# A perceiver block on eight cores: the value weights' low part, the last maxima of the first half and the last key subtraction change places

### Which function is being tuned?

```python
x = x + xattn(layernorm(x), ctx, ctx, Wq, bq, Wk, bk, Wv, bv, Wo, bo)   # 64 queries, 1601 context rows, 16 heads of 16
x = x + attn(layernorm(x), ...)      # a global and a local attention over the 64 rows
x = x + ffn(layernorm(x), ...)       # top-1 of 8 experts

def xattn(q, k, v, ...):
    qh, kh, vh = split(q @ Wq + bq), split(k @ Wk + bk), split(v @ Wv + bv)
    attn = softmax(qh @ kh.T / sqrt(16))
    return merge(attn @ vh) @ Wo + bo
```

### Which lines change?

The list has value tile 9 alone ahead of the last maxima of the first half, and tiles 10, 11 and 12 behind them. VectorE subtracts the value weights' low part right after `split_lo(1)`, ahead of the `k_lo` of chunk 1, and leaves the last `k_lo`, ("K", 1, 3), until the last maxima of the first half and `row_max` are done. TensorE waits for 7 of the 8 `k_lo` before the first half's scores, and for all 8 before the second half's.

```diff
--- before.py
+++ after.py
@@ -110,8 +110,8 @@
     V = lambda *ts: [("V", t) for t in ts]
     M = lambda c, n: [("M", c, n)]
     order = [("X",), ("K", 0, 0), ("QP",), ("K", 1, 0)] + K(1) + M(0, 0) + V(0, 1) + M(1, 0) + V(2)
-    order += M(0, 1) + V(3, 4) + K(2) + M(1, 1) + V(5, 6, 7, 8) + M(0, 2) + K(3) + V(9, 10) + M(0, 3)
-    order += V(11, 12) + [("MB", 0)]
+    order += M(0, 1) + V(3, 4) + K(2) + M(1, 1) + V(5, 6, 7, 8) + M(0, 2) + K(3) + V(9) + M(0, 3)
+    order += V(10, 11, 12) + [("MB", 0)]
 
     late = [[("MH", n, f)] for n in (2, 3) for f in range(2)] + [[("MB", 1)]]
     for s in range(len(STEPS)):
@@ -480,7 +480,7 @@
                 pe.wait_ge(row_max_ready, c + 1)
                 if c == 0:
                     pe.wait_ge(identr_ready, 1)
-                    pe.wait_ge(klo_ready, DC * NCH)
+                    pe.wait_ge(klo_ready, DC * NCH - 1 + c)
                 for g in range(PAIRS):
                     ins = pe.matmul(mb_bank[c][:, g * P:(g + 1) * P], row_max[:, c, g:g + 1].to_broadcast([P, P]),
                                     ident_r[:], start=True, stop=True)
@@ -488,8 +488,9 @@
 
             def score(s):
                 c, p = STEPS[s]
+                if p == 0:
+                    pe.wait_ge(klo_ready, DC * NCH - 1 + c)
                 if s == 0:
-                    pe.wait_ge(klo_ready, DC * NCH)
                     pe.wait_ge(qbd_ready, 2 * DC)
                     pe.wait_ge(v_ready, NP)
                 elif s == 1:
@@ -912,10 +913,10 @@
 
             for item in ORDER:
                 if item[0] == "K":
-                    keep_k_lo(*item[1:])
+                    if item != ("K", 1, NCH - 1):
+                        keep_k_lo(*item[1:])
                     if item == ("K", 1, 0):
                         split_lo(1)
-                    elif item == ("K", 0, 1):
                         dve.wait_ge(vhi_ready, 1)
                         dve.tensor_tensor(w_lo[:, :, D:2 * D], wv[:], w_hi[:, :, D:2 * D].bitcast(F32),
                                           ALU.subtract).then_inc(vlo_ready, 1)
@@ -924,6 +925,8 @@
                 elif item[0] == "M":
                     for f in range(2):
                         keep_max(*item[1:], f)
+                    if item == ("M", 0, NCH - 1):
+                        keep_k_lo(1, NCH - 1)
                 elif item[0] == "MH":
                     keep_max(1, *item[1:])
                 elif item[0] == "S":
```

### What did one profiled run look like?

How to read it: one execution, slowest core, us unless ns; L and a number is a source line. 1 busy time by engine, 2 the same in 40 slices (tenths; PEclk the granted TensorE clock), 3 DMA queues, 4 the chain that set the end, 5 groups by cost and what they waited for, 6 DMA issues and landing times.

```text
span 93.5 us, 2465 instructions; the slowest of 8 cores (92.6 to 93.5 us)
## 1 busy us (share of the span) xinstructions
PE 85.0 (91%) x1044; PEld 57.8 (62%) x1044; DVE 42.1 (45%) x100; ACT 41.9 (45%) x93; POOL 36.7 (39%) x57
## 2 busy tenths in 40 slices
PE   5997787999999969899999999999989999999970
PEld 2334655879789859777778888753535363535420
DVE  0216457883679592044493080064522343225910
ACT  5220747704452664967537566603731272124020
POOL 3130095899700008998999980000400240012000
PEclk9999999999999999999999999999999999999999
DMA  1989999999700000000000000000000000000001
GB/s 33 192 224 320 261 262 291 371 372 308 266 28 0 0 0 0 7 0 7 0 7 4 7 4 7 0 0 7 0 0 0 0 4 0 7 0 0 0 0 28
DMA packets 3051, 7.05 MB, mean 75 GB/s; under 512 B 280, under 2 KB 1760, under 8 KB 2912
## 3 DMA queue, kind: packets, MB, share of 16 engines
q1 hardware_dynamic: 3040, 6.90, 24.9%
HBM read 6.83 MB, written 0.07 MB: 74 GB/s over the span
## 4 chain that ended last, share of the span: by engine, by line
PE 67%; DVE 13%; DMA 6%; ACT 5%; issue 2%; POOL 1%; SPq 1%; DVEq 0%
PE banks L508 11%; PE banks L459 9%; PE banks L533 7%; PE banks L445 7%; DMA wk<-wk_dram 6%; PE banks L473 5%; PE banks L407 4%; PE banks L684 4%; DVE maxima L898 3%; PE banks L518 3%; PE banks L667 2%; PE banks L656 2%; PE banks L620 2%; PE banks L485 1%; POOL ctx_lo L316 1%
## 5 line engine op out<-in xcount | busy, mean ns | idle before, releaser
L898 DVE TENSOR_REDUCE maxima<-banks 128x2 f32<-128x896 f32 (+2 forms) x16 | 15.3, 988 | 8.0 <-PE banks L473 8.0
L780 ACT ACTIVATE probs<-banks 128x1024 f32<-128x1024 f32 (+1 forms) x14 | 13.5, 963 | 7.6 <-PE banks L518 7.6
L407 PE MATMUL banks<-ident_b 128*128 128x512 bf16 x38 | 11.1, 382 | 0.0
L316 POOL TENSOR_TENSOR ctx_lo<-raw,ctx_hi 128x448 fp32r<-128x448 f32 (+2 forms) x6 | 6.0, 1020 | 8.9 <-ACT ctx_hi L718 8.9
L733 ACT ACTIVATE k_hi<-banks,const 128x448 fp32r<-128x448 f32 (+2 forms) x8 | 4.8, 596 | 9.7 <-PE banks L445 9.7
L533 PE MATMUL banks<-probs,v 128*17 128x64 f32 (+1 forms) x416 | 8.3, 220 | 0.3 <-ACT probs L780 0.3
L459 PE MATMUL banks<-w_hi,ctx_hi 128*128 128x256 f32 (+1 forms) x26 | 7.8, 300 | 0.6 <-DVE w_lo L920 0.6
L885 DVE SCALAR_TENSOR_TENSOR k_lo<-banks,const,k_hi 128x448 fp32r<-128x448 f32 (+2 forms) x8 | 5.1, 636 | 6.0 <-ACT k_hi L733 6.0
L533 PEld LDWEIGHTS banks<-probs,v 128*17 128x17 f32 (+1 forms) x416 | 6.1, 97 | 2.3 <-issue 1.3
L407 PE MATMUL banks<-warm 128*128 128x512 bf16 x19 | 6.6, 514 | 1.0 <-DVE warm L861 1.0
L459 PE MATMUL banks<-w_lo,ctx_hi 128*128 128x256 f32 (+1 forms) x26 | 7.3, 282 | 0.0
(11 more groups left out here) (174 smaller groups left out, 163.1 us busy)
## 6 DMA issues: line engine op xcount, KB each, us to landing
ew<-expert_w_dram SPq DMA_DIRECT2D x1, 2048.0 KB, 15.1
raw<-ctx_t_dram SPq DMA_DIRECT2D x2, 448.0 KB, 8.1
wo_pad<-wo_dram SPq DMA_DIRECT2D x1, 512.0 KB, 11.8
raw<-ctx_t_dram SPq DMA_DIRECT2D x1, 449.0 KB, 10.5
lqkv<-l_wqkv_dram SPq DMA_DIRECT2D x1, 384.0 KB, 10.9
raw<-ctx_t_dram SPq DMA_DIRECT2D x1, 256.0 KB, 4.3
wk<-wk_dram SPq DMA_DIRECT2D x1, 256.0 KB, 5.9
wq<-wq_dram SPq DMA_DIRECT2D x1, 256.0 KB, 6.3
```

The costliest lines, as they stand in the source:

```text
L316: pool.tensor_tensor(ctx_lo[:, e, c], raw_part(n)[1][:, e], ctx_hi[:, e, c].bitcast(F32), ALU.subtract).then_inc((lo0_ready, lo1_ready)[e], 1)
L407: pe.matmul(idle, what[:], what[:].unsqueeze(1).to_broadcast([P, 4, P]), start=True, stop=True)
L780: act.activation(probs[s % PR][0:r, :, 0:n].rearrange("p h t i q -> p h t (i q)"), s_bank[0:r, s % SC * 2:s % SC * 2 + 2, 0:n * HALF * NQ] ...
L898: dve.tensor_reduce(maxima[:, c, 2 * f:2 * f + 2, n], max_banks(c, n, f)[:, :, 0:width(n, real=True)], AX.X, ALU.max).then_inc(m_taken, 1)
```

### What were the times without the change?

| | |
|---|---|
| time, median of 3 runs | 95.52 us (95.27 to 95.52) |
| the profiled execution: its time / its span | 95.33 us / 93.5 us |
| spans of the 8 cores | 92.6 to 93.5 us |
| granted TensorE clock, mean by core | 0.992 to 1.0 |
| TensorE busy | 85.0 us (91%) |
| VectorE / ScalarE / GpSimd busy | 42.1 / 41.9 / 36.7 us |
| TensorE's waits for VectorE: `w_lo` at L459, `row_max` at L485 | 0.6 us once, 1.0 us in two |
| chain of waits, share of the span | PE 67%, DVE 13%, DMA 6%, ACT 5% |

### What happened to the run time?

The kernel now needs 1.2% less time.

The changed kernel takes 94.35 us (94.19 to 94.37, 4 runs) against 95.46 us (95.27 to 95.52, 4 runs) before: ratio 0.9881, 95% interval 0.9866 to 0.9897, so 1.11 us are gone. The kernel is faster. Of the executions of the kernel before that the experiments are compared with, one at 102.75 us is left out, in which two cores of one die were granted 0.83 of their clock.

What follows compares the result with a forecast made beforehand. The prediction took TensorE, fed in a fixed order and standing still only for VectorE, to bound the kernel. It summed 95.52 - 0.35 - 0.50 = 94.7 us, expected between 94.3 and 95.2 us.

Steps and rivals of the forecast that it cites:

- TensorE starts the value tiles 0.6 us sooner: Early, at TensorE's 0.59 us wait for the value weights' low part: first two value tiles start about 0.6 us earlier.
- only 0.35 us of it are kept: Early, at the next maxima: banks come free only as VectorE reduces; VectorE's own 0.33 us wait is saved, counted as 0.35.
- the 0.68 us subtraction fits into VectorE's idle time: Early, on VectorE: the 0.68 us subtraction fits into 1.24 us of idle time, and no VectorE work moves later.
- TensorE's 0.78 us wait for `row_max` vanishes: End of the projections: last maxima 0.7 us earlier, row_max ready at about 34.25, so the 0.78 us wait goes.
- lets only 0.50 us through: End of the projections: ScalarE's sum runs until 35.20, its copy of max_all was at 35.70; 0.5 of 0.78 us kept.
- one chain that moves as a whole: Everything behind the projections' end: one chain of TensorE stages, moving as a whole.

Runs made afterwards that it cites:

- the late part: Against the kernel before, only the last maxima of the first half behind one value tile and the last key subtraction behind them: 94.70 us against 95.33 us, ratio 0.9947.

### Why was the prediction right, and where its terms were off?

The main cause: TensorE, which runs almost without a gap in a fixed order, waited twice for VectorE: the first wait (0.59 us) was exchanged for two smaller ones, which kept 0.35 us, and the second (0.78 us) all but vanished, which kept 0.61 us. Counted from the start of chunk 1's key projection, the first exponential moved from 25.17 to 24.21 us, 0.96 us sooner, and everything behind it by the same (0.97 us at the last exponential). The time went from 95.46 to 94.35 us, where 94.7 us had been predicted; the forecast sum was 0.85 us, against 0.96 us in the traces and 1.11 us in the times.

**Early: with the subtraction of the value weights' low part moved ahead of a key subtraction, TensorE starts the value tiles 0.6 us sooner.** Right: 0.63 us. TensorE now begins them the moment the first maxima matmuls are issued, with no wait.

**Early: only 0.35 us of it are kept, because the banks of the maxima come free at VectorE's pace.** Right, in size too. With the value weights' low part moved alone the first exponential came 0.35 us sooner and the kernel took 95.03 us against 95.33 us. TensorE's new waits are for VectorE's reductions (0.20 and 0.22 us), and by the third maxima stage the whole 0.6 us are used up; the 0.35 us come from that stage itself, which takes 0.51 us instead of 0.86 us, as predicted. When the reductions over chunk 0 were cut to 64 of 256 columns, the two waits vanished and the keys of chunk 2 began another 0.83 us sooner. Only four of the cores still had the 0.83 us at the first exponential; on the other four, whose granted clock fell to 0.81 for some microseconds, 0.23 us were left, and the time was 94.05 us.

**Early: the 0.68 us subtraction fits into VectorE's idle time and no VectorE work moves later.** This step failed. At its new place it took 1.53 us, filled the idle time of 1.24 us and more, and the key subtraction behind it began 0.13 us later (3.03 us after the start of chunk 1's keys, 2.90 us before). It overlaps there with GpSimd, which spreads the queries in two instructions. With GpSimd made to wait for it, the subtraction took 0.68 us. The overlap costs GpSimd too: its second instruction took 1.49 us in the changed kernel and 1.04 us before, while the first took 1.42 us in both, beside an earlier VectorE subtraction (of `ctx_lo`); with the wait both took 1.04 us. It cost nothing at the end, since even with the first value tile 0.20 us later (in that same run) chunk 2's keys began at the same point. The duration had been read at a place where GpSimd was all but done (15.30 to 15.98 us, with GpSimd's work ending at 15.37 us). The trace of the kernel before has that work in the very gap that the subtraction was to fill, which reaches from 13.46 to 14.70 us:

```profile
12.55 0.91 DVE L878 TENSOR_TENSOR ctx_lo<-raw,ctx_hi 128x448 fp32r<-128x448 f32 x1
12.94 2.43 POOL L322 TENSOR_TENSOR qbd_hi<-q_hi,const 128x512 fp32r<-128x512 f32 x2
```

The trace agrees to within 0.15 us: GpSimd's first spreading instruction runs from 12.75 to 14.17 us, and 14.17 plus 0.68 us is 14.85 us, where the subtraction ended at 14.72 us; 14.72 plus GpSimd's own 1.04 us is 15.76 us, where its second one ended at 15.62 us.

**Late: with the last maxima of the first half one value tile earlier, TensorE's 0.78 us wait for `row_max` vanishes.** Right, nearly whole: the spreading of `row_max` comes 1.08 us sooner, 0.35 us of it from the early part, so 0.73 us. The tile order does most of it. With the last key subtraction alone put back ahead of the last maxima, the spreading of `row_max` came 0.15 us later and the first exponential 0.04 us.

**Late: ScalarE, busy with a sum, lets only 0.50 us through.** The mechanism was right, and this is the term that was mis-sized: 0.61 us at the copy of `max_all` (23.90 to 22.94 us, less 0.35 us) and 0.60 us at the first exponential when the late part ran alone. The prediction took the end of ScalarE's sum, 35.20 us, as the earliest start. But the copy starts while the read of the accumulator still runs (it began at 34.55 us, the read ended at 34.66 us), 0.1 us before the queue looks free. The trace of the kernel before shows the same at the sum ahead, whose read ends at 34.54 us, with the next activation begun at 34.44 us:

```profile
34.35 0.19 ACT L748 ACTIVATION_READ_ACCUMULATOR sum_of<-wo_pad 128x1 f32 x1
34.44 0.37 ACT L739 ACTIVATE v<-banks 65x256 f32<-65x256 f32 x1
```

That ScalarE is the limit is shown: with its last sum put behind the copy, the copy came 0.12 us and the first exponential 0.10 us sooner.

**Behind: one chain that moves as a whole.** Right: 23.22 us from first to last exponential before, 23.21 us after, and 33.3 to 33.4 us from there to the end of the span in both.

With the measured terms the sum is 0.35 + 0.61 = 0.96 us, 94.5 us. The remaining 0.15 us of the 1.11 us are not explained by a step of the work. The interval of the ratio alone reaches from 0.98 to 1.28 us, and 16 further executions of the kernel before had a median of 95.33 us, 0.98 us above the changed kernel. In the traces the cores' start of chunk 1's keys is spread over 0.9 us before and 0.7 us after, while the slowest core sets the time; in the two profiled executions the latest start differs by 0.19 us, which with the 0.97 us makes the 1.14 us between their times to within 0.02 us. That this holds for the medians too was not tested.

### What carries over to other kernels?

When an instruction is moved into an idle gap, take its duration from rows in which the same neighbours run: GpSimd beside it more than doubled the subtraction here. Follow a removed wait to the next resource that is handed back at another engine's pace (here banks freed by reductions), and take the part of the gain that this pace lets through. Count stages from a common point within the kernel rather than from the span's start: the cores of a kernel then agreed within 0.07 us, where the times bounded the difference only to 0.3 us.

### What did the runs show of the hardware?

- A VectorE subtraction with both inputs in SBUF (128x512) took 0.68 us with GpSimd idle or waiting and 1.53 us beside GpSimd's two products of the same size, of which the second went from 1.04 to 1.49 us by it. VectorE's key subtraction, one of whose inputs lies in the banks, took 0.67 us beside the same GpSimd work and 0.68 to 0.69 us without.
- ScalarE begins the next activation about 0.1 us before the read of its accumulator ends (34.55 against 34.66 us after, 34.44 against 34.54 us before).
- In the run with short reductions, TensorE, without a gap from 15 us on, was granted a mean of 0.90 to 0.91 and then 0.83 to 0.85 of its clock between 20 and 30 us on one die only (0.81 in each microsecond from 23 to 29 us on core 0), and 1.00 on the other; from 30 us on, still 99% busy, it had 1.00 on both. The cause stays open. The first exponential stood 0.60 us apart between the dies (23.98 and 23.38 us), so most of what the shorter reductions had gained was lost again.
